# Row transfers of the scatter stage tied to PE's ranking half steps

### What is the reference?

```python
edge_index = jnp.stack([src, dst])
h = jnp.maximum(_layernorm(x), 0.0)
x = x + L0(h, edge_index, ...)     # h @ W_lin @ W_gcn, scaled by degrees, summed over edges, layer norm, relu
h = jnp.maximum(_layernorm(x), 0.0)
x = x + L1(h, edge_attr_128, edge_attr_128_n2, ..., edge_index)

# L1: attention of 4 heads over the edges of each node
dst = edge_index[0]                # here the array src
score = jnp.einsum('ehd,ehd->eh', q[dst], k) * scale
ex = jnp.exp(score - seg_max[dst])
attn = ex / denom[dst]
agg = jax.ops.segment_sum(v * attn, dst, num_segments=n)
return agg @ Wo + bo
```

### What was edited?

`scatter_rows` takes a function that gives the count to wait for. In the scatter stage every row transfer now waits for a count of `ranked`, read from the same table `SENT_BY` that places the key gathers: steps of rows 0 to 38 go over ranking steps 0 to 56, and rows 38 to 114 over 56 to 202, each let go three half steps early. The last transfer of the stage waits for half step 400 of 404. In layer 1 the counts stay as they were.

```diff
-AHEAD = {"l1_summed": 2}
+AHEAD = {"l1_summed": 2, "ranked": 3}
@@ scatter_rows
         if paced:
-            name, per_step, since = paced
-            need(pool, m[name], int(((i - since) * STREAMS + k) * per_step / STREAMS) - AHEAD[name])
+            name, count = paced
+            need(pool, m[name], count(i, k))
         pool.indirect_dma_start(out=m["table_s"], ...
@@ scatter_stage
+    def released(s, k):
+
+        at = s + k / STREAMS
+        (r0, s0), (r1, s1) = next(p for p in zip(SENT_BY, SENT_BY[1:]) if at <= p[1][1])
+        return int(2 * (r0 + (at - s0) * (r1 - r0) / (s1 - s0))) - AHEAD["ranked"]
@@ scatter_stage, gpsimd
         for i in range(POOL_STEPS[0]):
-            scatter_rows(m, pool, i, None)
+            scatter_rows(m, pool, i, ("ranked", released))
@@ layer1_stage, gpsimd
+        def released(i, k):
+            return int(((i - POOL_STEPS[1]) * STREAMS + k) * ROWS_EVERY / STREAMS) - AHEAD["l1_summed"]
+
         for i in range(POOL_STEPS[1], STEPS):
-            scatter_rows(m, pool, i, ("l1_summed", ROWS_EVERY, POOL_STEPS[1]))
+            scatter_rows(m, pool, i, ("l1_summed", released))
```

### Where does the old version spend its time?

How to read it: one execution, slowest core, us unless ns; L and a number is a source line. 1 busy time by engine, 2 the same in 40 slices (tenths; PEclk the granted TensorE clock), 3 DMA queues, 4 the chain that set the end, 5 groups by cost and what they waited for, 6 DMA issues and landing times.

```text
span 3957.7 us, 63127 instructions
## 1 busy us (share of the span) xinstructions
PE 2767.7 (70%) x20446; PEld 1988.9 (50%) x20446; DVE 2395.6 (61%) x4644; ACT 1877.8 (47%) x6123; POOL 1943.5 (49%) x1876
## 2 busy tenths in 40 slices
PE   3343566374756647565608572999999999999998
PEld 2112343142433324343305340777877777788888
DVE  7575688264745646565409880455555555688887
ACT  0232347263645546455408451455554455566664
POOL 5786606635444354454660475577777777100000
PEclk8555667687888878787859775999999999999999
DMA  3655513534343343433550596999999999777771
GB/s 118 197 163 157 154 34 98 172 92 140 102 132 110 100 136 109 125 120 106 160 158 1 175 282 206 316 342 347 357 341 339 339 345 341 232 222 222 222 222 58
DMA packets 551829, 751.11 MB, mean 190 GB/s; under 512 B 192202, under 2 KB 427806, under 8 KB 551498
## 3 DMA queue, kind: packets, MB, share of 16 engines
q1 hardware_dynamic: 422458, 439.00, 37.4%
q0 software_dynamic: 96160, 291.60, 19.9%
q10 hardware_dynamic: 32880, 16.39, 1.4%
HBM read 500.16 MB, written 246.06 MB: 189 GB/s over the span
## 4 chain that ended last, share of the span: by engine, by line
PE 54%; another core or an unknown queue 16%; DVE 10%; issue 9%; ACT 9%; DMA 0%; DVEq 0%; SPq 0%; ACTq 0%
PE bank L1622 10%; PE bank L1649 9%; PE bank L1045 9%; PE bank L1631 5%; PE bank L1026 5%; PE bank L1640 4%; PE bank L940 4%; ACT row_base L694 3%; ACT work L733 3%; PE bank L1616 2%; DVE parts L849 2%; PE bank L1997 1%; PE bank L987 1%; DVE qm L1341 1%
## 5 line engine op out<-in xcount | busy, mean ns | idle before, releaser
L615 POOL DMA_INDIRECT table_s<-ring,place x1612 | 1753.0, 1087 | 833.4 <-issue 452.1
L733 ACT CAST work<-bank 128x392 bf16<-128x392 f32 x784 | 361.3, 498 | 753.4 <-remote 508.2
L1026 PE MATMUL bank<-xres 128*128 128x98 bf16 x3136 | 263.8, 219 | 645.7 <-issue 320.5
L694 ACT ACTIVATE row_base<-row_base 128x196 f32<-128x196 f32 x1414 | 495.8, 355 | 195.0 <-DVE row_base L786 147.9
L786 DVE TENSOR_TENSOR row_base<-bank,among_all 128x784 f32<-128x784 f32 x202 | 196.1, 971 | 621.3 <-remote 346.2
L1026 PEld LDWEIGHTS bank<-xres 128*128 128x128 bf16 x3136 | 182.6, 103 | 737.3 <-issue 339.9
L1045 PE MATMUL bank<-parts,work 128*128 128x384 bf16 x2401 | 503.2, 368 | 0.0
L1684 ACT COPY exT<-bank 128x384 f32<-128x384 f32 x596 | 268.6, 483 | 452.9 <-PE bank L1640 219.9
L1622 PE MATMUL bank<-kT,G 128*128 128x512 f32 (+2 forms) x1192 | 477.1, 509 | 3.0 <-ACT kT L1677 2.5
L1649 PE MATMUL bank<-kv_rows,exT 128*128 128x129 f32 x3576 | 476.0, 279 | 0.5 <-issue 0.2
L1725 DVE TENSOR_REDUCE gmax<-bank 128x1 f32<-128x384 f32 (+1 forms) x400 | 301.1, 753 | 235.5 <-PE bank L1622 155.8
(11 more groups left out here) (299 smaller groups left out, 4088.9 us busy)
## 6 DMA issues: line engine op xcount, KB each, us to landing
kv_rows<-table_s SPq DMA_DIRECT2D x196, 816.0 KB
ring<-in_kv SPq DMA_DIRECT2D x278, 512.0 KB
kv_rows<-table_s SPq DMA_DIRECT2D x204, 408.0 KB, 4.0
ring<-in_kv POOLq DMA_DIRECT2D x124, 512.0 KB
table_s<-ring,place POOLq DMA_INDIRECT x1612
G<-G_dram SPq DMA_DIRECT2D x400, 64.0 KB
G_dram<-gst ACTq DMA_DIRECT2D x50, 256.0 KB
x_dram<-xres ACTq DMA_DIRECT2D x5, 640.0 KB
```

The costliest lines, as they stand in the source:

```text
L615: pool.indirect_dma_start(out=m["table_s"], out_offset=bass.IndirectOffsetOnAxis(ap=m["place"][0:n, i, k:k + 1], axis=0), in_=m["ring"][0: ...
L694: last = nc.scalar.activation(at, at, ACT.Identity, accum_out=m["place_f"][:, i % 2, h * STREAMS // 2 + k:h * STREAMS // 2 + k + 1])
L733: nc.scalar.copy(m["blocks"][:, t % 2, :, at:at + 4 * GN].rearrange("p h (g w) -> p g h w", w=GN), m["bank"][4 + e % 2][:, 0:4 * GW].rearr ...
L1026: last = pe.matmul(m["bank"][4 + e % 2][:, g * GW:(g + 1) * GW], m["hot_l"][:, k, x * 4 + g, :], m["hot_w"][:, k, x * 4 + g, :], start=(g ...
```

### How fast was the old version?

| | |
|---|---|
| timed runs | 3203.98 us median of 3 (3201.07 to 3205.41) |
| span of the profiled execution | 3957.7 us |
| PE busy | 2767.7 us (70%) |
| DVE busy | 2395.6 us (61%) |
| GpSimd busy | 1943.5 us (49%) |
| ACT busy | 1877.8 us (47%) |
| row transfers L615 | 1612, mean 1087 ns |
| DMA queues q1, q0 | 439.00 and 291.60 MB |

### What was expected?

The prediction took the scatter stage's ranking chain, disturbed by transfer bursts, as the bound: 1,505 us plus perhaps 1,650 us makes 3155, some 50 us is disturbance, about half to go; 3204 - 29 = 3175 us, range 3125 to 3212.

### What happened to the run time?

New time over old: 1.0047, so close to no change.

The changed kernel took 3218.14 us (median, 3217.05 to 3218.83) against 3203.47 us before: ratio 1.0047, 95% interval 1.0033 to 1.0061, so 14.7 us slower.

The account below looks back on a forecast made before the run.

Parts of the forecast that it names:

- the ranking chain sets the stage's end: Scatter stage: ranking steps through TensorE, VectorE, ScalarE and back set its end, with GpSimd's row transfers off that chain.
- the transfers go out in bursts, and a burst hurts the chain: Scatter stage: 34 ranking matmuls beside 60 transfers in 100 us, 132 beside none; GpSimd idles 472.8 us in 21 stops.
- the floor of 3155 us: Whole kernel: 1,505 us of scatter stage plus perhaps 1,650 us untraced after it, leaving some 50 us for disturbance.
- 1505 us for the stage: Scatter stage: 90 us of start, 47 steps at 10 us and 155 at 6.1 us.
- 1650 us for what follows: After the scatter stage: 1,758 us in the profile, taken as perhaps 1,650 us untraced.
- 1.46 us for each transfer: From step 56 on: 608 transfers get 890 us, where one takes 1.087 us, so GpSimd keeps up.
- The way to the other side: Untraced kernel hardly stalls in bursts; transfers moved into the last 18 steps slow each by 1 us or so: 3222 us; slower 0.14.
- quiet end: End of the scatter stage, expected to be lost when the change spreads the row transfers over the half steps.

### Why was the prediction wrong?

The prediction expected a gain of 29 us, to 3175 us, from spreading bursts of row transfers; the kernel became 14.7 us slower, 3218.14 us.

**The main cause.** GpSimd sends the attribute rows, and layer 1 can't begin before the rows of the first 136 steps, 1,088 transfers, have landed. GpSimd works at these almost without a pause from 88 us on, so it has no slack. The change made it wait for PE's half steps for 16.9 us beyond its usual gaps, all but 0.3 us of it between 300 and 480 us, where a ranking step was slow. It never made that up: its work up to the 1,088th transfer stayed the same (1335.9 against 1335.1 us), its idle time grew by 15.8 us, and layer 1 began 17.3 us later. The timed kernel became 14.7 us slower (ratio 1.0047, interval 1.0033 to 1.0061). With the waits taken out again it took 3203.98 us, with the waits in the first 38 steps alone 3218.20 us, and with those from step 38 on alone 3204.98 us. With a lead of six half steps instead of three, at which hardly a wait bound, it took 3204.29 us. And 5.3 us of added work on GpSimd that no one used made the kernel without waits 5.5 us slower.

**Step that failed: that the ranking chain sets the stage's end, with GpSimd's transfers off it.** It was nearer the other way round. 39 us more of VectorE's work in the ranking left the ratio at 0.9998 (interval 0.9989 to 1.0007) and the ranking's end where it was; PE no longer waited for GpSimd's key gathers. GpSimd's busy share of 49% over the whole disturbed span hid this: from 88 us to the start of layer 1 it is 1343.4 of 1689 us (80%) in the undisturbed trace, and the gaps of 0.3 us between transfers fill most of the rest.

**Step that failed: that the transfers go out in bursts, and a burst hurts the chain.** It came from a profiled execution 754 us longer than the timed ones. In an undisturbed trace of the same program the 472.8 us for which GpSimd was said to wait for room for key gathers shrink to 2.1 us, all of it the usual gaps, and the 508.2 and 346.2 us of unnamed waits of ScalarE and VectorE don't appear at all. GpSimd sends 63 to 67 transfers in every 100 us from 200 to 400 and from 600 to 1400 us, and PE did 130 ranking matmuls in 100 us with 63 of them beside it. There was nothing to smooth. The prediction saw the 754 us and took most of those waits off, but kept the mechanism and a gain of 29 us.

**Terms that were mis-sized: the floor of 3155 us.** The prediction added 1505 us for the stage and 1650 us for what follows, and half of the 50 us left over was to be the gain. In the undisturbed trace the ranking ends at about 1448 us, some 57 us below the 1505, and some 1750 us follow, 100 us more than the 1650. The 50 us of disturbance came from these two terms and not from anything in the kernel.

**Term that was mis-sized: 1.46 us for each transfer, where one takes 1.087 us, so that GpSimd keeps up.** A transfer costs its time and the gap behind it. Between 600 and 1400 us 513 transfers were busy 614.4 us, 1.198 us each, and with the gap 1.50 us. GpSimd could not keep up with 1.46 us: from step 38 on it was always later than the half step that it should have waited for, and the pacing did nothing there.

**Term that was left out: the pace of the first 38 steps.** The prediction worked out only the pace from ranking step 56 on. In the first part 304 transfers go over 56 ranking steps, 0.184 step each. From 238 to 472 us a ranking step took 10.2 us. By that, this pace allots about 1.9 us to a transfer, an estimate, where GpSimd needs 1.5 us. Here PE was the slower one. GpSimd used up its lead of three half steps and then stood still eight times between 400 and 475 us, for 2 to 3.6 us each, and the loss comes from here.

**The way to the other side** named 3222 us, near the measured time. Its first half was right: the untraced kernel doesn't stall in bursts. The second half, transfers moved into the last steps that slow them, didn't occur. Without the waits GpSimd is as busy at the end of the stage as before it (71 transfers in 1400 to 1500 us), so there is no quiet end for transfers to fall into. The loss was made before 480 us, and that the figure came near is luck.

**Another way that was ruled out.** In the changed kernel the nodes stage waits 56.0 us for a load of x that stands behind row loads. With that load on another queue the 56 us were gone, the wait of layer 1 for its rows grew from 87.5 to 143.6 us, and the time stayed at 3216.54 us.

**What stays open.** With a lead of one half step the median rose by only 3.5 us, though GpSimd was held 10.5 us longer in the profiled execution, itself 5.7 us longer than the next of the five. A kernel with 40 short operations of VectorE on SBUF added was 0.17% faster than before, although its trace has GpSimd busy longer and layer 1 later. With the squares of the variances done by ScalarE the kernel was 10.0 us faster, of which the trace shows 3.3 us at the start of layer 1; the rest is not explained.

### What carries over to other kernels?

Before a producer is paced, ask whether it ever has time to spare: count its operations in windows of 100 us, and price it by adding a few us of useless work to it. Pacing an engine that has no slack can only lose, and waits that hold it for 17 us early cost nearly that at the end. Work out the pace in every stretch at that stretch's own speed, and count the gap between operations as part of each. And where the profiled execution is far longer than the timed ones, take its waits as evidence of that execution alone, and look for an undisturbed trace of the same program before building on a mechanism.

### What did the hardware show?

An operation of VectorE with both inputs in SBUF mostly holds back an indirect transfer that GpSimd issues under it until the operation has ended; the transfer then takes about 0.85 us more. Under operations of 3.5 us it took 4.79, 4.56 and 3.72 us against 0.97 us. The last of these ended 0.84 us behind its operation; behind the other two VectorE had begun a further operation on SBUF, and the transfers ended 0.90 and 0.85 us behind that one. In the kernel without waits, from 600 to 1400 us, the 257 row transfers issued under a `tensor_tensor` with both inputs in SBUF took 1.43 us in the mean, and eight in ten of them ended 0.84 to 0.85 us behind it. The other 222, issued under an operation that reads PSUM, took 0.97 us, none over 0.99 us. With 40 operations of 0.86 us on SBUF added, the 11 row transfers issued under them took 1.39 us in the mean; with 40 that read PSUM, the 13 under them took 0.97 us. The mean of all transfers didn't move (1168 against 1167 ns), since few of the added operations met a transfer and the meetings with other operations shifted. Cutting four operations of 3.5 us sped the kernel up by 4.6 us.

The Trainium skill, "SBUF — State Buffer", section "Who interferes with whom", says that a VectorE instruction with two SBUF inputs contends with a GpSimd instruction that reads SBUF. The traces agree, in the figures above; the row numbers of these indirect transfers lie in SBUF. The same section reports that `tensor_tensor` was not seen stalling DMAs; here it did stall indirect ones.

In the kernel without waits, 1549 of the 1612 row transfers were preceded by a gap of at least 0.30 us on GpSimd, also where they waited for nothing that the profile shows, and the others by one of 0.16 to 0.19 us. The 608 waits added from step 38 on, which never bound, cost nothing that could be measured (ratio 1.0002).
